# A recommendation tower on one core: all 39 fields in slots of four, and the sum over a tile's fields moved to ScalarE and GpSimd

### Which function is being tuned?

```python
def _cin_layer(X0, Xi, W, b):                       # X0: 512 x 39 x 16
    Wr = W.reshape(H, F0_, Fi)                      # H = 128; Fi = 39, 128, 128
    return jnp.einsum('hjk,bjd,bkd->bhd', Wr, X0, Xi) + b[None, :, None]
...
for W, b in Ws:
    Xi = _cin_layer(X0, Xi, W, b)
    res.append(Xi.sum(axis=2))
z = jnp.concatenate(res, axis=1)
...
h = jnp.concatenate([z, dense_ctx], axis=1)
h = jnp.maximum(h @ W_top1 + b_top1, 0.0)
h = jnp.maximum(h @ W_top2 + b_top2, 0.0)
y = h @ W_top3
```

### What was edited?

All 39 fields go into slots: ten to a tile, the last of three fields (384 columns). The summed fields go with all that served them: the repeated loads `xr`, their products on GpSimd, their matmuls, ScalarE's second copy of the first layer's output (`x1f`) and VectorE's final addition. The first slot of a tile has a new kind, A: ScalarE writes its scaled pieces straight into `acc`, which starts the sums. Of the other nine, five are V and four are D. VectorE's reduction R becomes three dependent GpSimd additions (`sum_up`), the last of which adds the bias. The first layer's seven matmuls are spread over a group at 4.6 slots' distance, and in the first group GpSimd makes the second group's products before anything else. The first and the last group have orders of their own, and some loops and bank assignments are rewritten to fit.

```diff
-NB = 7
-NA = NF - NB
-NS = NA // 4
+NS = 10
 SG = TG * NS
-KIND = "DVVVDVVV"
-NV = KIND.count("V")
+KIND = "AVDVVDVDVD"
+NV = NS - KIND.count("D")
 YB = 7
...
+def fields_of(k):
+    return range(4 * k, min(4 * k + 4, NF))
...
 LAG_V = 1.1
-FIN_AT = [15, 19, 23, 27]
+O_ACT = 1.3
+MIDDLE = dict(m=[1.4 + 4.6 * c for c in range(NCH)], x1=(30, 31), o=[21, 30, 40, 50], e=24.5,
+              n=[8.5, 17.5, 26.5, 35.5], g=[3 + 1.5 * i for i in range(QF)], p=[20 + 2.2 * c for c in range(NCH)],
+              q=[], r=[12.5, 22.5, 32.5, 42.5])
+FIRST = dict(MIDDLE, m=[9 + 3.2 * c for c in range(NCH)], q=[0.1 * c for c in range(NCH)])
+LAST = dict(MIDDLE, o=[21, 30, 38, 50])
...
-POOL_ORDER = ("GG" + "FG" * 4 + "F" * 3 + "P" + "GP" * 4 + "PP")
-POOL_FIRST = ("F" * NB + "Q" * NCH + "G" * QF + "P" * NCH)
...
-            sp.dma_start(w1_raw, w1[:, NB * H:NF * H]).then_inc(s_w1, 16)
-            sp.dma_start(w1b[:, :, :].rearrange("p c h -> p (c h)"), w1[:, 0:NB * H]).then_inc(s_const, 16)
+            sp.dma_start(w1_raw, w1).then_inc(s_w1, 16)
...
-            def repeat(g):
-
-                for i in range(NB):
-                    sp.dma_start(xr[:, i, :], bass.AP(xt.tensor, g * GC + (19 + i) * B * D,
-                                                      [[0, P], [1, GC]])).then_inc(s_xr[i], 16)
...
-            def summed_fields(g, t, i):
-                if t == 0:
-                    pe.wait_ge(s_prodb, count(g, NB, i + 1))
-                if i == 0:
-                    bank_free(g, ("B", t, 0))
-                mm = nc.tensor.matmul(bank(("B", t, 0))[:, 0:H], xr[:, i, t * P:(t + 1) * P], w1b[:, i, :],
-                                      start=(i == 0), stop=(i == NB - 1))
...
-                nc.tensor.matmul(o, hi, w_hi[:, c], start=True, stop=False)
-                nc.tensor.matmul(o, hi, w_lo[:, c], start=False, stop=False)
-                nc.tensor.matmul(o, lo, w_hi[:, c], start=False, stop=True).then_inc(s_y, 1)
+                n = len(fields_of(k)) * H
+                c = slice(k * 512, k * 512 + n)
+                nc.tensor.matmul(o[:, 0:n], hi, w_hi[:, c], start=True, stop=False)
+                nc.tensor.matmul(o[:, 0:n], hi, w_lo[:, c], start=False, stop=False)
+                nc.tensor.matmul(o[:, 0:n], lo, w_hi[:, c], start=False, stop=True).then_inc(s_y, 1)
 
             def outer_product(g, par, t, ps):
-                pe.wait_ge(s_chain, chained(g, TILE_CHAIN[t][-1]))
+                pe.wait_ge(s_x2, count(g, TG, t + 1))
...
             def scale(g, par, t, k):
-                ps = bank(("L", t * NS + k, 0))
+                ps = bank(g, ("L", t * NS + k, 0))
                 act.wait_ge(s_y, count(g, SG, t * NS + k + 1))
-                f = NB + 4 * k
-                for i in range(4):
+                to = acc[:, t % 2, :] if KIND[k] == "A" else ps
+                if KIND[k] == "A":
+
+                    of, of_t = (g, t - 2) if t >= 2 else (g - 1, t + 2)
+                    if there(of):
+                        act.wait_ge(s_halves, count(of, TG, of_t + 1))
+                for i, f in enumerate(fields_of(k)):
                     c = slice(i * H, (i + 1) * H)
-                    last = nc.scalar.mul(ps[:, c], ps[:, c], embs[:, par, t, f + i:f + i + 1])
+                    last = nc.scalar.mul(to[:, c], ps[:, c], embs[:, par, t, f:f + 1])
                 last.then_inc(s_scaled, 1)
...
-            def sum_up(g, t):
-                after(g, previous(("R", t, 0)))
...
-                nc.vector.reduce_sum(x2[:, t, :], acc[:, t % 2, :].rearrange("p (i h) -> p h i", i=4),
-                                     axis=AX.X).then_inc(s_chain, 1)
-
-            def add_fields(g, t):
...
-            def fields(g, i):
-                if i == 0:
-                    pool.wait_ge(s_x1f, count(g, 1, 1))
-                pool.wait_ge(s_xr[i], count(g, 16, 16))
-                nc.gpsimd.tensor_tensor(xr[:, i, :], xr[:, i, :], x1f[:, :], ALU.mult).then_inc(s_prodb, 1)
...
+            def sum_up(g, t):
+
+                n = count(g, TG, t)
+                pool.wait_ge(s_chain, chained(g, tile_chain(g, t)[-1]))
+                pool.wait_ge(s_fold, n)
+                nc.gpsimd.tensor_tensor(halves[:, :], acc[:, t % 2, 0:2 * H], acc[:, t % 2, 2 * H:],
+                                        ALU.add).then_inc(s_halves, 1)
+                pool.wait_ge(s_halves, n + 1)
+                pool.wait_ge(s_x2, n)
+                nc.gpsimd.tensor_tensor(fold[:, :], halves[:, 0:H], halves[:, H:], ALU.add).then_inc(s_fold, 1)
+                pool.wait_ge(s_fold, n + 1)
+                if not (isinstance(g, int) and g < 1):
+
+                    pool.wait_ge(s_outer, n + 1 - TG)
+                nc.gpsimd.tensor_tensor(x2[:, t, :], fold[:, :], b1r[:, :], ALU.add).then_inc(s_x2, 1)
```

More of the change, by code:

```diff
@@ L81 @@
[L81 to L90, removed]
-def chained(g, what, before=0):
[L95 to L100, removed]
@@ L103, in pe_order @@
[L103 to L114, removed]
@@ L115 @@
[L115 to L127, removed]
@@ new lines, with chain_order, pe_order @@
+LAST = dict(MIDDLE, o=[21, 30, 38, 50])
+def chain_order(at):
+    steps = [(at["x1"][1], ("X", 0, 0))]
+    for t in range(TG):
+        for k in range(1, NS):
+            steps.append((t * NS + k + (LAG_V if KIND[k] == "V" else 0.2), (KIND[k], t, k)))
+    return steps
+def pe_order(at):
+    steps = [(s, ("L", s, 0)) for s in range(SG)] + [(at["e"], ("E", 0, 0))]
+    steps += [(x, ("N", i, 0)) for i, x in enumerate(at["n"])]
+    steps += [(m, ("M", c, 0)) for c, m in enumerate(at["m"])]
+    return steps + [(s, ("O", t, 0)) for t, s in enumerate(at["o"])]
@@ new lines, in act_order, with pool_order, in_bodies, late @@
+def act_order(at):
+    steps = [(t * NS + k, (KIND[k], t, k)) for t in range(TG) for k in range(NS) if KIND[k] != "D"]
+    steps += [(at["e"] + 0.5, ("E", 0, 0)), (at["x1"][0], ("X", 0, 0))]
+    return steps + [(s + O_ACT, ("O", t, 0)) for t, s in enumerate(at["o"])]
+def pool_order(at):
+    return [(x, (kind.upper(), i, 0)) for kind in "gpqr" for i, x in enumerate(at[kind])]
+def in_bodies(order):
+    def late(at):
+        return [(x - SG, False, what) for x, what in order(at) if x >= SG]
+    def own(at):
+        return [(x, True, what) for x, what in order(at) if x < SG]
+    def sort(steps):
+        return [(mine, what) for x, mine, what in sorted(steps)]
+    return {"first": sort(own(FIRST) + late(MIDDLE)), "middle": sort(own(MIDDLE) + late(MIDDLE)),
+            "last": sort([(x, True, what) for x, what in order(LAST)] + late(MIDDLE))}
@@ new lines, in body_of, with there @@
+def body_of(g):
+    return {0: "first", NG - 1: "last"}.get(g, "middle") if isinstance(g, int) else "middle"
+def there(g):
+    return not isinstance(g, int) or 0 <= g < NG
+PE_ORDER, ACT_ORDER, CHAIN = in_bodies(pe_order), in_bodies(act_order), in_bodies(chain_order)
+POOL_ORDER = in_bodies(pool_order)
+BANKED = {kind: [(what, own) for own, what in steps if what[0] in "LOEN"]
+          for kind, steps in PE_ORDER.items()}
+assert all(len(BANKED[kind]) % YB == 0 for kind in ("first", "middle"))
@@ new lines, with bank_number, chain_counts @@
+assert [w for w, _ in BANKED["first"]] == [w for w, _ in BANKED["middle"]]
+def bank_number(g, what, own):
+    return BANKED[body_of(g)].index((what, own)) % YB
+def chain_counts(kind):
+    counts, n = {}, 0
+    for own, what in CHAIN[kind]:
+        if kind == "first" and not own:
+            continue
+        n += len(fields_of(what[2])) if what[0] == "D" else int(what[0] == "V")
+        counts[own, what] = n
+    return counts, n
+CHAIN_AT = {kind: chain_counts(kind)[0] for kind in CHAIN}
@@ new lines, with tile_chain @@
+CHAINS = chain_counts("middle")[1]
+LATE = CHAINS - chain_counts("first")[1]
+def tile_chain(g, t):
+    own = [what for mine, what in CHAIN[body_of(g)] if mine and what[0] != "X" and what[1] == t]
+    after = [what for mine, what in CHAIN["middle"] if not mine and what[0] != "X" and what[1] == t]
+    return own if body_of(g) == "last" else own + after
+def chained(g, what, before=0):
+    own = (True, what) in CHAIN_AT[body_of(g)]
+    body = g if own else g + 1
+    n = CHAIN_AT[body_of(body)][own, what] - before
+    return n if isinstance(body, int) and body == 0 else count(body, CHAINS, n - LATE)
@@ L133, in count @@
+SCALED_AT = {(t, k): t * NV + k + 1 - KIND[:k + 1].count("D") for t in range(TG) for k in range(NS)}
 def count(g, per_group, within):
@@ L184, in build @@
         bias = sb("bias", [P, 16])
-        b1z = sb("b1z", [P, 2, H])
-        y = [pb(f"y{i}") for i in range(YB)]
+        b1r = sb("b1r", [P, H])
+        h1 = sb("h1", [P, 4, B])
+        y = [pb(f"y{i}")[:, :] for i in range(YB)]
         ps_x1 = pb("ps_x1")
@@ L214, in build @@
         s_y = sem("s_y")
-        s_yb = sem("s_yb")
         s_scaled = sem("s_scaled")
         s_chain = sem("s_chain")
+        s_halves = sem("s_halves")
+        s_fold = sem("s_fold")
+        s_x2 = sem("s_x2")
```

(179 more changed lines are left out.)

135 lines of the change are left out of this document (43 added, 92 removed).

### What does the profiler show before the change?

The page is one execution under the profiler, slowest core; times in us unless marked ns, Lnnn a source line. Parts: engine busy times, 40 slices in busy tenths (PEclk is TensorE's granted clock), DMA queues, the critical chain, the costliest instruction groups (busy, mean ns, idle before and its releaser), DMA issues.

```text
span 694.0 us, 13011 instructions
## 1 busy us (share of the span) xinstructions
PE 655.3 (94%) x3004; PEld 488.6 (70%) x3004; DVE 541.3 (78%) x1104; ACT 489.7 (71%) x1703; POOL 445.4 (64%) x410
## 2 busy tenths in 40 slices
PE   0388999999999999999999999999999999989998
PEld 0156678686878777777878686877777777867563
DVE  2565679888888888888889888888888888898641
ACT  0273677787777777787877787777777787887641
POOL 5788887776778676767778777767775624050320
PEclk9998999999999999999999999999999999999999
DMA  6664642636463353535362737364554633181000
GB/s 217 151 127 104 164 129 65 132 105 118 118 119 118 95 141 67 154 68 141 73 138 78 124 111 118 118 111 126 93 144 71 163 53 60 29 256 56 0 1 0
DMA packets 83100, 73.83 MB, mean 106 GB/s; under 512 B 49265, under 2 KB 52209, under 8 KB 82818
## 3 DMA queue, kind: packets, MB, share of 16 engines
q1 hardware_dynamic: 77954, 72.21, 43.6%
q0 software_dynamic: 5120, 1.32, 2.5%
HBM read 70.25 MB, written 1.94 MB: 104 GB/s over the span
## 4 chain that ended last, share of the span: by engine, by line
PE 87%; POOL 6%; issue 2%; DMA 2%; SPq 1%; DVE 1%; ACT 1%; POOLq 0%; DVEq 0%
PE y L444 16%; PE y L445 16%; PE y L446 16%; PE y L430 14%; PE ps_x L422 13%; PE y L452 5%; POOL rows L797 4%; DMA xr<-xt 2%; PE y L526 2%; POOL xr L810 1%; PE y L504 1%; PE y L547 1%; PE y L537 1%; PE y L535 1%; PE y L536 1%
## 5 line engine op out<-in xcount | busy, mean ns | idle before, releaser
L596 ACT ACTIVATE y<-y,embs 128x128 f32<-128x128 f32 x1536 | 421.9, 365 | 111.1 <-PE y L446 102.5
L706 DVE TENSOR_TENSOR acc<-y,acc 128x512 f32<-128x512 f32 x384 | 265.1, 690 | 52.2 <-ACT y L596 35.0
L444 PE MATMUL y<-w_hi,x_hi 128*128 128x512 f32 x512 | 270.5, 528 | 2.7 <-ACT embs L566 1.2
L810 POOL TENSOR_TENSOR xr<-xr,x1f 128x512 f32<-128x512 f32 x112 | 142.7, 1288 | 95.8 <-DMA xr<-xt 94.7
L445 PE MATMUL y<-w_lo,x_hi 128*128 128x512 f32 x512 | 201.3, 393 | 0.0
L446 PE MATMUL y<-w_hi,x_lo 128*128 128x512 f32 x512 | 201.2, 393 | 0.0
L797 POOL DMA_INDIRECT rows<-in_table,idx x160 | 156.3, 977 | 42.7 <-issue 27.2
L658 POOL TENSOR_TENSOR xb<-xb,xa 117x512 f32<-117x512 f32 x105 | 133.3, 1289 | 43.6 <-DMA xb<-xt 42.6
L422 PE MATMUL ps_x<-xb,w0s 117*128 117x512 f32 x224 | 116.9, 608 | 32.4 <-DVE xb L658 28.2
L444 PEld LDWEIGHTS y<-w_hi,x_hi 128*128 128x128 f32 x512 | 96.8, 189 | 48.1 <-issue 18.4
L430 PEld LDWEIGHTS y<-w1b,xr 128*128 128x128 f32 x896 | 120.0, 192 | 13.0 <-POOL xr L810 1.6
(11 more groups left out here) (64 smaller groups left out, 255.5 us busy)
## 6 DMA issues: line engine op xcount, KB each, us to landing
xr<-xt SPq DMA_DIRECT2D x112, 256.0 KB, 7.5
xb<-xt SPq DMA_DIRECT2D x112, 234.0 KB
xa<-xt SPq DMA_DIRECT2D x16, 234.0 KB
rows<-in_table,idx POOLq DMA_INDIRECT x160
xb<-in_w SPq DMA_DIRECT2D x1, 2496.0 KB, 15.5
outer<-in_w SPq DMA_DIRECT2D x1, 2048.0 KB, 10.6
embd<-embs SPq DMA_DIRECT2D x128, 10.0 KB
xt<-rows SPq DMA_DIRECT2D x80, 20.0 KB
```

The costliest lines, as they stand in the source:

```text
L444: nc.tensor.matmul(o, hi, w_hi[:, c], start=True, stop=False)
L596: last = nc.scalar.mul(ps[:, c], ps[:, c], embs[:, par, t, f + i:f + i + 1])
L706: nc.vector.tensor_tensor(a, ps[:, :], a, ALU.add).then_inc(s_chain, 1)
L810: nc.gpsimd.tensor_tensor(xr[:, i, :], xr[:, i, :], x1f[:, :], ALU.mult).then_inc(s_prodb, 1)
```

### How fast was the old version?

| | before |
|---|---|
| median of 3 runs | 696.24 us (694.55 to 697.24) |
| the profiled execution | 695.85 us, span 694.0 us |
| TensorE (PE) busy | 655.3 us, 94% |
| VectorE (DVE) busy | 541.3 us, 78% |
| ScalarE (ACT) busy | 489.7 us, 71% |
| GpSimd (POOL) busy | 445.4 us, 64% |
| TensorE's granted clock, mean | 0.995 |
| chain of waits that ended last | PE 87%, POOL 6% |
| transposes of two successive groups begin at | 299.83 and 336.86 us |

### Did it help?

The kernel needs nearly the same time, 0.45% less.

| | before | after |
|---|---|---|
| median (15 runs each) | 696.49 us | 693.32 us |
| ratio, 95% interval | | 0.9955 [0.9944, 0.9966] |
| profiled span | 694.0 us | 691.4 us |
| first slot begins, last slot's last matmul begins | 38.24, 638.03 | 39.49, 629.68 |
| transposes of two successive middle groups apart | 37.16 us | 36.52 us |

The kernel became 0.45% faster where some 24 us, 3.4%, were forecast. The spans divide into three parts: the first slot begins 1.25 us later, the slots of the sixteen groups take 9.6 us less (590.2 instead of 599.8 us), and what follows the last slot takes 5.75 us more (61.7 instead of 56.0 us). How much of the later first slot comes from the change is open: in the traces of the changed kernel and its six variants, whose edits take effect behind it, it begins anywhere from 39.28 to 41.19 us.

What follows compares the result with a forecast made beforehand. TensorE's issue times were taken to set the pace, plus the two ends: 22 us saved over sixteen groups, 3 to 4 gained at the front, about 1.5 lost at the end, some 24 in all, giving 672 us, range 664 to 686.

Steps and rivals of the forecast that it cites:

- TensorE's sum: Sixteen groups: summed fields removed save 6.2 us a group, new slots add 4.85; net 1.35 to 1.4 us, 22 over sixteen.
- VectorE's sum: Each group: additions, multiply-adds and 1.4 us for the first layer's output need 32.1 us on VectorE, before waits.
- the step behind it: In the groups: VectorE's 32.1 us fit a period of 35.7 us, with less room, so TensorE keeps setting the pace.
- The move of the first layer: In the groups: the first layer's work is only moved, with no gain or loss counted.
- The rival: Groups: non-overlapping multiply-adds (344 ns) and additions waiting 136 ns make VectorE the limit, 38.6 us a group, about 718; slower 0.07.
- The front: Kernel start: GpSimd makes the second group's pairs first, removing TensorE's 3.67 us wait; gives 3 to 4 us.
- The tail: Kernel end: three dependent GpSimd additions replace one VectorE reduction; about 1.5 us lost.

### Why was the prediction wrong?

The forecast was 672 us, 664 to 686; the kernel took 693.3 us, 0.45% less than before and not 3.4%. By the spans some 21 us are missing: about 10 in the fourteen middle groups, 5 in the first group, 4 behind the last slot, and 1 each in the later first slot and in the last group.

**Main cause.** In the middle groups VectorE's in-order chain of additions and multiply-adds, not TensorE, decides at one place in each when the next slot can start, so only 0.64 of the 1.4 us expected a group were won. With VectorE's multiply-adds cut to a quarter of their columns, and TensorE's instructions left as they are, the kernel took 675.3 us, a group 35.76 us instead of 36.52, and no slot of TensorE waited for VectorE; with ScalarE's in-place scalings cut in the same way it took 694.1 us and a group stayed at 36.51.

**TensorE's sum was right.** The prediction took 6.2 us a group away for the summed fields and added 4.85 us for the new slots, 1.35 to 1.4 us net. With VectorE's multiply-adds shortened the group fell from 37.16 to 35.76 us, by 1.40.

**VectorE's sum was right too, and the step behind it failed.** It was counted at 32.1 us a group, and 31.98 us were measured. The prediction set this against a period of 35.7 us and concluded that VectorE had less room but enough. But the room isn't where the work is. While TensorE does first-layer matmuls VectorE can catch up, and in the new order they don't cover the whole group: seven of them lie at 4.6 slots' distance, and thirteen slots, with the 1.35 us of VectorE's work on the first layer's output, lie between the last and the next group's first. This stretch takes TensorE 10.68 us with the narrow multiply-adds and 11.44 us in the changed kernel, and the 0.76 us between them are all that a group loses. Elsewhere VectorE idles for ScalarE, 2.94 us in four waits in the group shown. The last group has no first-layer matmuls at all, and VectorE sets its pace: from first slot to last it takes 32.91 us, with the narrow multiply-adds 28.70.

The move of the first layer, put at nothing, was worth something, though it worked against the miss: with its matmuls put back at two slots' distance, and VectorE's and ScalarE's turn on its output with them, the kernel took 711.4 us, 37.53 us a group. The move is worth 1.0 us a group, and without it the change would have been slower than the kernel before.

**The rival named the right engine for another reason.** It let VectorE become the limit by multiply-adds that don't overlap and by 136 ns of wait at every addition, 38.6 us a group. The multiply-adds overlap as before (283 ns of busy time, 344 ns each). The additions did wait, 182 ns each (58.2 us over 320), mostly for ScalarE's slots (44.1 us), but in the middle group looked at not in the stretch where TensorE then stands. The limit came from how much work falls into one stretch, not from the sum over a group.

**The front.** Three to four microseconds were expected from making the second group's pairs first. That wait of 3.67 us went, but a wait of 5.50 us came in front of the first outer product, because the tile's sum is now GpSimd's and stands behind seven gathers there. So the first group took 44.95 us and before 44.87, where nearly 5 us less were forecast. With the first fold put ahead of the gathers the kernel took 690.7 us, 2.7 less, and a later fold was waited for 2.35 us. The prediction looked at what the new order did for the pairs and not at what the sums, new on the same engine, would stand behind. The first slot itself began 1.25 us later; the prediction left the start out, and why it is later stays open.

**The tail.** Put down at 1.5 us for the three additions on GpSimd, it cost 5.75. The last outer product comes 2.45 us later behind the last slot than it did. Only 0.88 of that is the longer way from VectorE's last sum to the outer product (2.00 instead of 1.12 us); 1.57 is VectorE ending later behind TensorE (4.52 instead of 2.95 us). The rest, 3.3 us, comes behind the outer product: the granted clock was 0.61 from 640 to 647 us, and 1.00 in the same place before. TensorE had stood 1.98 us in front of that outer product, before 0.24; with the narrow multiply-adds it stood 0.94 us, and the clock fell there too, for a shorter time. What makes it fall wasn't isolated: with the same 1.98 us of stall, the time from that outer product to the end lay between 53.6 and 56.9 us in five kernels, against 51.9 before.

The Trainium skill, in "TensorE: Matmul & The Clock Gate", section "What's actually happening", calls half the clock the default, which activity lifts. The trace agrees as far as it shows it: behind the 5.50 us stall at the front the granted clock was 0.50 from 64 to 68 us and 0.84 over the next two, with matmuls without gaps from 64.72 us on.

The Trainium skill, in "Perfetto Trace Analysis", section "Identifying the Most-Contended Engine", warns that busy matmuls are a bad measure since they are pipelined, and calls occupancy a fair measure for VectorE. The first half is borne out: TensorE was busy 36.15 of 36.51 us in a group that had 0.75 us to give. For finding the limit the second half would have misled here: VectorE was busy only 88% of that group and set its length.

### What carries over to other kernels?

An engine that is busy most of a period (here 88%) and works in a fixed order is a candidate for the limit: don't set its mean load against the period, but lay its work beside the leading engine's over the stretch in which the leader makes the most work for it, and ask how far the buffers between them let one run ahead (here seven PSUM banks; no run varied their number). When a reduction moves to an engine that also issues loads and products, check what stands in front of it in that engine's order at the start and at the end of the kernel, where its waits of 5.50 and 1.98 us stood open here. To learn which of two busy engines limits, narrow the operands of one at a time and leave every instruction and wait in place.

### What did the runs show of the hardware?

A multiply-add from PSUM over 32 columns takes 244 ns, and over 128 columns 344 ns; in busy time, where four of them overlap, 183 and 283 ns. Three quarters of the columns are thus worth 100 ns.

Between an addition and the multiply-add that waits for it VectorE pauses 0.036 us in the groups that run in the hardware loop and 0.105 us in those written out in line, in both kernels (means of the gaps in the timeline). In the last groups, written out, a tile of the changed kernel takes VectorE 8.45 us (619.24 to 627.69 us); before it took 8.14 (616.36 to 624.50). Why the two differ wasn't tried.

GpSimd's three additions of a fold take 0.73, 0.45 and 0.45 us and with their gaps 1.8 us, against 1.07 us of VectorE's single reduction before.
